# A second normalisation and expert choice in batches inside the last attention head

**Trace summary.** One profiled execution on the slowest core, in us unless ns is written; L12 is line 12 of the kernel. 1 busy time (PEld: TensorE's weight loads), 2 busy tenths in 40 slices (PEclk: granted clock), 3 DMA queues, 4 the chain that ended last, 5 costly groups with the idle time before them and its releaser, 6 DMA issues.

```text
span 1066.0 us, 24158 instructions
## 1 busy us (share of the span) xinstructions
PE 1015.5 (95%) x9522; PEld 812.8 (76%) x9522; DVE 695.2 (65%) x1335; ACT 461.5 (43%) x784; POOL 314.3 (29%) x226
## 2 busy tenths in 40 slices
PE   5999899999999999999999999999999965999996
PEld 5767786688678867976697769777976745899895
DVE  6799546854785478457645774577457676666664
ACT  5454335434443344335434543454345472334442
POOL 0000163215421522252224322612320002455542
PEclk9999999999999999999999999999999976999998
DMA  9666827772786277637853885378447599644442
GB/s 349 241 112 103 153 80 145 151 149 80 152 153 140 87 158 150 130 101 148 157 123 104 151 161 143 92 142 148 120 133 134 102 318 353 166 76 77 76 77 31
DMA packets 308885, 151.00 MB, mean 142 GB/s; under 512 B 276776, under 2 KB 297662, under 8 KB 307624
## 3 DMA queue, kind: packets, MB, share of 16 engines
q1 hardware_dynamic: 298600, 125.07, 52.7%
q0 software_dynamic: 10176, 24.39, 8.7%
HBM read 56.96 MB, written 23.61 MB: 76 GB/s over the span
## 4 chain that ended last, share of the span: by engine, by line
PE 85%; DVE 8%; DMA 3%; issue 2%; ACT 1%; POOLq 0%; POOL 0%; ACTq 0%; DVEq 0%; SPq 0%
PE ps L1148 59%; PE ps L1233 17%; PE ps L1238 9%; DMA arena<-arena 2%; DVE arena L832 1%; DVE arena L818 1%; DVE arena L808 1%; DVE arena L855 1%; ACT arena L608 1%; DVE arena L853 1%; DVE arena L873 1%; DMA arena<-yn_rows_dram,arena 1%; DMA arena<-in_x_dram 0%; PE ps L1286 0%; DMA out_dram<-arena 0%
## 5 line engine op out<-in xcount | busy, mean ns | idle before, releaser
L1148 PE MATMUL ps<-arena 128*128 128x169 f16 (+7 forms) x6570 | 709.2, 269 | 13.4 <-DVE arena L873 4.7
L1148 PEld LDWEIGHTS ps<-arena 128*128 128x128 f16 (+1 forms) x6570 | 529.7, 99 | 178.1 <-issue 5.7
L633 ACT ACTIVATE arena<-arena,shift 128x1354 f32<-128x1354 f32 x88 | 125.4, 1425 | 222.5 <-DVE arena L832 191.8
L1233 PE MATMUL ps<-arena 128*128 128x256 f16 x1848 | 216.3, 273 | 1.2 <-DMA arena<-arena 1.2
L1233 PEld LDWEIGHTS ps<-arena 128*128 128x128 f16 x1848 | 180.4, 98 | 26.0 <-DVE acc L844 1.5
L818 DVE CUSTOM_DVE_ANT_0 arena<-ps,arena 128x1354 f32<-128x1354 f32 x88 | 137.6, 1564 | 85.4 <-PE ps L1148 48.3
L608 ACT ACTIVATE arena<-ps 128x676 f16<-128x676 f32 (+4 forms) x132 | 99.4, 759 | 199.0 <-PE ps L1148 197.3
L608 ACT ACTIVATE arena<-arena 128x54 f16<-128x54 f32 (+5 forms) x222 | 155.3, 746 | 56.7 <-DMA arena<-arena 49.8
L526 POOL TENSOR_TENSOR arena<-arena,wscale 128x1024 f32<-128x1024 f32 x32 | 62.8, 1962 | 391.1 <-DMA arena<-in_L_ffn_W_dram 312.1
L873 DVE SCALAR_TENSOR_TENSOR arena<-ps,arena 128x678 f16<-128x678 f32 (+3 forms) x120 | 106.6, 897 | 99.7 <-ACT arena L608 99.7
L832 DVE TENSOR_TENSOR arena<-arena 128x1354 f16<-128x1354 f32 x88 | 137.4, 1562 | 0.0
(11 more groups left out here) (138 smaller groups left out, 328.9 us busy)
## 6 DMA issues: line engine op xcount, KB each, us to landing
arena<-in_L_ffn_W_dram SPq DMA_DIRECT2D x32, 512.0 KB, 4.6
w_split_dram<-arena POOLq DMA_DIRECT2D x32, 512.0 KB, 4.7
arena<-w_split_dram SPq DMA_DIRECT2D x8, 2048.0 KB, 11.0
arena<-in_adj_dram SPq DMA_DIRECT2D x1, 4062.0 KB, 17.3
arena<-arena SPq DMA_TRANSPOSE x217, 3.6
arena<-in_L_gnn_Wk_dram SPq DMA_DIRECT2D x4, 512.0 KB, 6.4
arena<-in_L_gnn_Wq_dram SPq DMA_DIRECT2D x4, 512.0 KB, 9.4
arena<-in_L_gnn_Wv_dram SPq DMA_DIRECT2D x4, 512.0 KB, 12.4
```

Of the source, the lines that this page charges most:

```text
L633: A.activation(prob[:, 0:N], logits, ACT.Exp, bias=shift[:], scale=1.0 / HALF, accum_out=col(sums, t)).then_inc(s["exp_done"], 1)
L1148: last = M.matmul(dst, lhs(a), rhs(b), start=start and n == 0, stop=stop and n == 2)
L1233: last = M.matmul(out_ps, probT[:, i % 2, 0, c * P:(c + 1) * P], vo[:, b, c, :], start=c == 0 and b == 0, stop=False)
```

**Old kernel.**

- time, median of 3 (lowest to highest): 1067.15 us (1065.06 to 1067.41)
- the profiled execution's own time, and its span: 1067.87 us, 1066.0 us
- mean granted TensorE clock: 0.98
- busy: PE, DVE, ACT, POOL: 1015.5, 695.2, 461.5, 314.3 us
- memory traffic: 57.0 MB read and 23.6 MB written

**Reference program.**

```python
def layernorm(x): return (x - mean(x)) / sqrt(var(x) + 1e-5)

x = x + attention(layernorm(x))     # 1354 rows of 256, 8 heads, dense adjacency bias and mask
y = layernorm(x)
out = x + ffn(y)

def ffn(y):
    logits = y @ Wg + bg                              # 8 experts
    top, idx = top_k(logits - max(logits), 2)
    score = softmax(top)
    h = gelu(einsum('td,edf->etf', y, W1) + b1)       # 256 -> 1024, exact gelu
    o = einsum('etf,efd->etd', h, W2) + b2            # 1024 -> 256
    return sum over the 2 chosen experts of score * o
```

**Patch.** Tiles 0 to 5 are normalised a second time in two batches of three inside the last head (the root as a guess by GpSimd and one Newton step on VectorE), split in two parts on ScalarE and VectorE, and turned by the DMA queue in between the turns of the probabilities; tiles 6 to 10 follow in batches of two, two and one with ScalarE's root, and are turned on TensorE. The gates of tiles 0 to 2 stand between the last `attend`s, and the top two are taken in four groups. The ranks come in two parts, tiles 0 to 9 and tile 10, and the row in a block is worked out from the rank by a rounding add and no longer with integers. The row's place no longer shares memory with the normalised rows, so `row_hot` waits for no store. The rows are stored tile by tile by GpSimd's queue, once the last turn of probabilities has landed. Loads of experts 1 to 4 stand together after the last score; those from expert 5 on wait for the first two gathers. VectorE makes `block_id` itself. The rest of the diff is renamed semaphores and another layout of the arena.

```diff
+EARLY = 6
+BATCHES = ((0, 3), (3, EARLY), (EARLY, 8), (8, T - 1), (T - 1, T))
 
...
-        rank = ps[:, 7, 0:(T + 1) * E].rearrange("p (t e) -> p t e", e=E)
+
+        GLOG = ((0, 3, 7), (3, EARLY, 4), (EARLY, T - 1, 7), (T - 1, T, 4))
...
+            def row_turn(t):
+
+                sp.wait_ge(s["ynsp_lo"], t + 1)
+                sp.dma_start_transpose(ynT[:, t, :, :, :].rearrange("p s f n -> p (s f) n"),
+                                       ynsp[:, t, :, :].rearrange("p s d -> p (s d)")).then_inc(y_turned[t // 3], 16)
+
             sp.wait_ge(s["proj_done"], GROUPS * h + 12)
-            expert_in(0)
             for t in range(T):
                 turn(h, t)
+                if t == 0:
+                    sp.wait_ge(s["logits_done"], T * h + 1)
+                    expert_in(0)
                 if t == 2:
                     sp.wait_ge(s["piece_stored"], 16 * 4 * E)
                     sp.dma_start(wg_sb, Wg.rearrange("(f p) e -> p f e", p=P)).then_inc(s["gate_in"], 16)
                     sp.dma_start(bgbc, bg.partition_broadcast(P)).then_inc(s["gate_in"], 16)
-            expert_in(1)
-            expert_in(2)
-            yn_tiles = ynsp.rearrange("p t s d -> p t (s d)")
-            for a, b in ((0, 5), (5, T)):
-                sp.wait_ge(s["ynsp_lo"], b)
-                sp.dma_start(yn_rows[a * P:b * P, :].rearrange("(t p) d -> p t d", p=P), yn_tiles[:, a:b, :]).then_inc(s["yn_stored"], 16)
-            sp.dma_start(yn_rows[NP:N + P, :], yn_tiles[0:N + P - NP, 0, :]).then_inc(s["yn_stored"], 16)
-            sp.wait_ge(s["acc_done"], T * H + 1)
-            sp.dma_start(b2bc, b2.partition_broadcast(P)).then_inc(s["b2_loaded"], 16)
+                    sp.dma_start(b2bc, b2.partition_broadcast(P)).then_inc(s["b2_loaded"], 16)
+                if t == 6:
+                    row_turn(0)
+                if t == 7:
+                    row_turn(1)
+                    row_turn(2)
+            for k in range(3, EARLY):
+                row_turn(k)
+            sp.wait_ge(s["logits_done"], T * H)
+            for e in range(1, 5):
+                expert_in(e)
             experts_in(range(3))
-            for e in range(3, 5):
-                expert_in(e)
             sp.wait_ge(s["base_ready"], T)
             for rows, view in token_rows(out, acc[:, :, :]):
                 sp.dma_start(rows, view).then_inc(s["base_stored"], 16)
...
+            expert_in(5)
             experts_in((3,))
-            expert_in(5)
-            experts_in((4,))
             x_turn(2)
             expert_in(6)
+            experts_in((4,))
...
-            for k in range(2):
-                pool.wait_ge(s["block_hot_ready"], k + 1)
-                gp.tensor_tensor(block_id[:, k, :, :], block_hot[:, k, :, :],
-                                 ids[:, 0:T].unsqueeze(2).to_broadcast([P, T, BLOCKS]), ALU.mult).then_inc(s["block_id_ready"], 1)
+            for n, (a, b) in enumerate(((0, 3), (3, EARLY))):
+                pool.wait_ge(s["var2_done"], n + 1)
+                gp.tensor_tensor(rstd[:, a:b], std[:, a:b], minus_half[:, 0:b - a], ALU.pow).then_inc(s["guess2_done"], 1)
+            pool.wait_ge(s["turned_lo"], 16 * T * H)
+            for t in range(T):
+                pool.wait_ge(s["ynsp_lo"], t + 1)
+                rows = ynsp[:, t, :, :].rearrange("p s d -> p (s d)")
+                gp.dma_start(yn_rows[t * P:(t + 1) * P, :], rows).then_inc(s["yn_out"], 16)
+                if t == 0:
+                    gp.dma_start(yn_rows[NP:N + P, :], rows[0:N + P - NP, :]).then_inc(s["yn_out"], 16)
 
...
+            def root(n, a, b):
+
+                act.wait_ge(s["var2_done"], n)
+                A.activation(std[:, a:b], std[:, a:b], ACT.Sqrt, scale=1.0 / (S_X * S_X)).then_inc(s["std2_done"], 1)
...
-                    A.activation(std[:, 0:T - 1], std[:, 0:T - 1], ACT.Sqrt).then_inc(s["std2_done"], 1)
+                    if last and t == 6:
+                        for k in range(3):
+                            row_scaled(k)
+                            row_hi(k)
+                    if last and t == 8:
+                        for k in range(3):
+                            row_base(k)
+                    if last and t == 9:
+                        for k in range(3, EARLY - 1):
+                            row_scaled(k)
+                            row_hi(k)
...
 
-            for t in range(T + 2):
-                if t == 5:
-                    act.wait_ge(s["var2_done"], 2)
-                    A.activation(std[:, T - 1:T], std[:, T - 1:T], ACT.Sqrt).then_inc(s["std2_done"], 1)
-                if t < T:
-                    act.wait_ge(s["yn_ready"], t + 1)
...
-                if t >= 2:
-                    act.wait_ge(s["ynT_done"], t - 1)
-                    copy(ynT[:, t - 2, :, :, :].rearrange("p s f n -> p (s f n)"), ynT_ps[(t - 2) % 4], 1.0).then_inc(s["ynT_ready"], 1)
+            row_scaled(EARLY - 1)
+            row_hi(EARLY - 1)
+            A.activation(act_dummy[:, 1:2], zero[:], ACT.Sqrt)
+            root(3, 6, 8)
+            for t in range(6, 8):
+                row_scaled(t)
+                row_hi(t)
+            for t in range(3, EARLY):
+                row_base(t)
+            root(4, 8, 10)
+            for t in range(8, 10):
+                row_scaled(t)
+                row_hi(t)
+            row_base(6)
+            row_T_out(6)
+            row_T_out(7)
+            root(5, 10, 11)
...
+            def ln_newton(n, a, b):
+
+                w = rhalf[:, 0:b - a]
+                dve.wait_ge(s["guess2_done"], n)
+                V.tensor_tensor(w, rstd[:, a:b], rstd[:, a:b], ALU.mult).then_inc(s["newton2_step"], 1)
+                dve.wait_ge(s["newton2_step"], 3 * n - 2)
+                V.tensor_tensor(w, w, std[:, a:b], ALU.mult).then_inc(s["newton2_step"], 1)
+                dve.wait_ge(s["newton2_step"], 3 * n - 1)
+                V.tensor_scalar(w, w, -0.5 * S_X, 1.5 * S_X, ALU.mult, ALU.add).then_inc(s["newton2_step"], 1)
+                dve.wait_ge(s["newton2_step"], 3 * n)
+                V.tensor_tensor(rstd[:, a:b], rstd[:, a:b], w, ALU.mult).then_inc(s["rstd2_done"], 1)
+
...
+            def top_two(g):
+
+                a, b, bank = GLOG[g]
+                dve.wait_ge(s["gates_done"], b)
+                V.scalar_tensor_tensor(glog[:, a:b, :], glog_ps(a, b, bank), 1.0 / (S_X * S_W), bgbc.unsqueeze(1).to_broadcast([P, b - a, E]),
+                                       ALU.mult, ALU.add).then_inc(s["glog_ready"], 1)
+                dve.wait_ge(s["glog_ready"], g + 1)
+                for t in range(a, b):
+                    V.max(top8[:, t, :], glog[:, t, :]).then_inc(s["top8_ready"], 1)
+                dve.wait_ge(s["top8_ready"], b)
+                for t in range(a, b):
+                    V.max_index(idx8[:, t, :], top8[:, t, :], glog[:, t, :]).then_inc(s["idx_ready"], 1)
...
+            def place(n, a, b, ranks):
+
+                dve.wait_ge(s["rank_done"], n)
+                V.tensor_tensor(pick[:, :, a:b, :], one[:, :, a:b, :], ranks.unsqueeze(1).to_broadcast([P, 2, b - a, E]), ALU.mult).then_inc(s["place_step"], 1)
+                dve.wait_ge(s["place_step"], 2 * n - 1)
+                V.tensor_reduce(rankp[:, :, a:b], pick[:, :, a:b, :], AX.X, ALU.add).then_inc(s["place_step"], 1)
+                dve.wait_ge(s["place_step"], 2 * n)
+                V.tensor_scalar(floor[:, :, a:b], rankp[:, :, a:b], 0.5 - P // 2, FLOOR, ALU.add, ALU.add).then_inc(s["floor_ready"], 1)
+                dve.wait_ge(s["floor_ready"], n)
+                V.tensor_scalar(block_e[:, :, a:b], floor[:, :, a:b], FLOOR, None, ALU.subtract).then_inc(s["block_e_ready"], 1)
+                V.scalar_tensor_tensor(neg_row[:, :, a:b], floor[:, :, a:b], FLOOR, rankp[:, :, a:b], ALU.subtract, ALU.subtract).then_inc(s["neg_row_ready"], 1)
...
+                    if last and t in (6, 9):
+                        row_vars("2", t - 6, t - 3, EPS * S_ACC * S_ACC)
+                    if last and t in (7, 10):
+                        row_lo(3 * (t // 3) - 6)
+                        row_lo(3 * (t // 3) - 5)
                     if t == 3 and not last:
                         rows_var(h + 1)
...
+                    if last and t in (6, 9):
+                        n = t // 3 - 1
+                        ln_newton(n, 3 * n - 3, 3 * n)
+                        ln_bias(n, 3 * n - 3, 3 * n)
+                        ln_base(n, 3 * n - 3, 3 * n)
+                    if last and t == 7:
+                        row_lo(2)
                     if t == 7 and not last:
                         rows_lo(h + 1)
                     if last and t == 8:
                         dve.wait_ge(s["wg_hi"], 1)
                         V.scalar_tensor_tensor(wg_s[:, 1, :, :], wg_sb, S_W, wg_s[:, 0, :, :], ALU.mult, ALU.subtract).then_inc(s["wg_lo"], 1)
                 if last:
+                    row_vars("2", 6, 8, EPS * S_ACC * S_ACC)
                     gather_rows(h, T - 3)
```

(163 more changed lines are left out.)

274 lines of the change are left out of this document (133 added, 141 removed).

**Forecast.** The prediction took one serial chain through VectorE to set the 24.7 us from last attention product through gather; -2.4 - 2.3 + 0.5, near -4.2 us, gave 1063.0 us, range 1058 to 1066.

**Outcome.** New time over old: 1.0049, so close to no change.

The kernel with the change takes 1073.27 us (median of 20 runs, 1069.81 to 1076.65), the kernel before 1067.45 us (20 runs, 1065.06 to 1071.64). The ratio is 1.0049 with a 95% interval of 1.0038 to 1.0060: slower by about 5.2 us by the ratio; the medians differ by 5.8 us. The profiled execution has a span of 1071.6 us where the kernel before had 1066.0.

A forecast was written before the change was run, and what follows sets the result against it.

The forecast's parts named there:

- The chain gets shorter, by 2.4 us up to the last gates and by 2.3 us from there on.: Last attention product to gather: 10.4 us to the gates becomes about 8, then 14.3 us becomes about 12.
- The prediction's reading of VectorE's backlog: Before tile 10's late sum: VectorE's pause fills, so the sum starts some 3 us later than it could.
- I allow 0.5 us for a later last product.: Last attention head: new row work mostly hides in VectorE's and ScalarE's pauses, delaying the last product by 0.5 us.
- The gather should keep about its 5.93 us.: Gather before the first expert block: its length stays about 5.93 us, with loads at 387 to 405 GB/s throughout.
- the strongest way to a slower kernel: Before the gather: row stores queue behind 8 MB of loads, release some 890, about 1070 us; slower had chance 0.08.
- What follows is unchanged.: Expert stage after the gather: claimed to take the same time as before, so no term in the sum.
- the same megabytes only move by a few microseconds: Loads from the last attention product to the gather: same bytes at 387 to 405 GB/s, shifted a few microseconds.

The follow-up runs named there:

- both repairs: The kernel after, with expert 0 and b2 loaded behind the last head's turns and experts 2 to 4 once row stores landed: 1079.19 us, ratio 1.0098.

**Why the prediction was wrong.**

The prediction forecast 1063.0 us (1058 to 1066) with a chance of 0.80 of faster; the change made the kernel slower, 1073.27 against 1067.45 us (ratio 1.0049, interval 1.0038 to 1.0060).

**The main cause.** The chain of small operations became shorter by 3.8 us, as it was meant to, but what the change did to the transfers beside it cost more: 2.9 us in front of the chain, where two loads made the turns of probabilities slow, 3.7 us behind it, where the gather waited for the last row store, and 2.2 us in the blocks of experts. From the last attention product to the first dozen microseconds of the experts the DMA engines have little to spare. In the kernel before they are busy at shares of 0.96, 1.02, 1.00, 0.86 and 0.92 in the five stretches of 10 us from 860 to 910, at up to 405 GB/s: loads of experts of 2 MB each, the row stores, b2, the output's base and the gathers. The change starts the loads of experts 1 and 2 8.1 us later (866.27 instead of 858.15), and puts 3 MB, expert 0 and b2, where turns of probabilities are due.

What shows that the bytes count: with the loads of expert 0 and b2 taken out of the attention head, the first gathered block came 1.3 us sooner than in the kernel before (98.7 against 100.0 us, from the head's first turn), and the rest took 181.3 instead of 173.4 us, for a total of 1075.46, which is 7.0 us above the kernel before on the same chip. The same kernel with the loads of experts 5 to 7 cut from 2 MB to 8 KB each (their blocks computed with another expert's weights) took 1068.14, with a rest of 174.0, which is 0.9 us above the kernel before on its chip. Six megabytes less is some 6 us less. Even so it is only level with the kernel before (ratio 1.0003, interval 0.9989 to 1.0017), which does carry them: with the loads cut the gather was released 3.4 us sooner than there (90.7 against 94.1 us), but took 7.35 us instead of 5.93. The bytes of these three loads are thus not the whole of what ate the gain.

Part of the price of a late load is TensorE's clock. In the kernel with the two loads taken out of the head, TensorE stopped for 3.37 us in front of the third block, and the 144 products behind the stop took 13.50 us where 10.77 us are usual, at a granted clock of 0.66 in that stretch of 10 us: 3.37 us of pause cost 6.1 us, most of the difference between the two rests.

**The ledger** of the two profiled executions, 1066.0 and 1071.6 us, in the order of time:

| part | before | after | difference |
|---|---|---|---|
| to the last head's first turn | 792.61 | 793.50 | +0.89 |
| to the end of the last attention product | 69.37 | 72.29 | +2.92 |
| from there to the tokens | 24.39 | 20.57 | -3.82 |
| tokens to the start of the gather | 0.29 | 3.99 | +3.70 |
| gather, to the first block on TensorE | 5.97 | 5.64 | -0.33 |
| rest | 173.37 | 175.61 | +2.24 |

The first line is no effect of the change that the runs could show: a build of the kernel before that differed only in later loads began the same head at 795.11.

**The chain gets shorter, by 2.4 us up to the last gates and by 2.3 us from there on.** Right, and somewhat less than forecast: the last product to the last gates took 8.8 instead of 10.4 us, from there to the tokens 11.7 instead of 14.0 us, 3.82 us in all instead of 4.7. The prediction's reading of VectorE's backlog held as well: tile 10's sum starts at 869.34, 3.55 us after its product ended, where 3 us were estimated.

**"I allow 0.5 us for a later last product."** This step failed, in its size and in its reason. It was 2.92 us. The prediction weighed only the row work on VectorE and ScalarE against their pauses, and that weighing was right: with the two loads behind the turns again and all row work in place, the last product came at 69.6 us from the first turn, against 69.4 in the kernel before. The loads did it. One turn of probabilities beside the load of expert 0 took 8.44 us instead of 3.85, and TensorE stopped for 1.62 us. The kernel before with nothing but that load moved to the same place had its last product 2.3 us later and took 1070.21 against 1068.48 us (ratio 1.0013, interval 1.0004 to 1.0022). The diff showed the move; the prediction's sum had no term for it.

**"The gather should keep about its 5.93 us."** Right, 5.60 us, but its release was not. The prediction named the row stores queued behind 8 MB of loads as the strongest way to a slower kernel, with a release at some 890, gave it 0.08 in all, and put 1070 us on it. This is what came: released at 890.35, after a last store of 128 KB that took 16.27 us from issue to landing. The Trainium skill says in "DMA: Bandwidth & Descriptors", section "Issuing engines are not separate DMA queues", that transfers issued by different engines run on the same DMA engines and interleave. The trace agrees: GpSimd's eleven row stores of one size took from 2.2 to 16.8 us to land; the first, issued 1.7 us ahead of SyncE's loads, took 2.2 us, and those issued from 867.9 on, behind the loads' first issue, 11.6 us or more. But it was not the whole of it either: with the loads of experts 3 and 4 held back until the stores had landed, the gather waited for the tokens alone and was released 3.4 us sooner, and the kernel took 1074.65 us, no less than the change: its gather took 7.27 us and the part behind it 178.2 instead of 175.6 us.

**"What follows is unchanged."** This step failed as well. The prediction saw 387 and 405 GB/s in the passage and concluded that "the same megabytes only move by a few microseconds". The part after the first block grew by 2.24 us in the change, with pauses of 0.70 and 1.62 us in front of blocks where the kernel before has one of 0.88 us. In the ledger this term alone does not turn the sign: without it the change would still be slower, by the late product and the wait for the store. But it is the step that kept the repairs from paying. Wherever one of these two or both were removed and the loads of experts 5 to 7 stayed in place, the first block came sooner and the part behind it grew by more: 178.2 us with a first block at 100.8, 181.3 with 98.7, 185.0 with 97.7, against 175.6 with 102.5 in the change.

**What stays open.** That bytes cost time is shown by leaving them out in a kernel with the shorter chain. The kernel before was not run without the same loads, so what the shorter chain is worth once they are gone is not known; nor were they left out of the change as it stands. That another order of the same bytes would make the change a gain was not found. Loading experts 5 to 7 later, one at a time, cost the kernel before 6.8 us (1073.62 against 1066.84) and left the change with its two loads put back at 1072.94, level with it. Loads 1 and 2 ahead of the row turns of tiles 3 to 5, where the kernel before has them in time, were not tried. The change also gives the DMA engines work that TensorE had before, the turning of the rows of tiles 0 to 5. Between 862 and 866, with three of these turns under way, the engines' share is 0.85 at 171 GB/s, where the kernel before has 1.02 at 436 GB/s. These turns stand in every variant with the shorter chain, and what they cost was not measured. Nor was the share of the pauses that comes from the queue's order of waits, and not from the bytes, taken apart: with both repairs made, one pause of 8.62 us stood behind a wait for a load in SyncE's queue.

**What to carry to other kernels.**

Where a compute engine idles beside DMA engines at a share near 1, the idle time may already be in use: price a shorter chain there also by the bytes that still have to land before the next stage, and ask at what time each large load starts before and after. A change that moves a load needs a term in the sum for the small transfers beside it, since those are what the compute engines wait for. When one wait is removed and the time stays, add up the part behind it: here it grew by as much or more each time that the large loads stayed in their places.

**What the runs showed of the hardware.**

- A turn of 11 blocks of 128 x 128 in float16 took 3.5 to 4.1 us in the last head of the kernel before, where no large load stands beside it, and 8.44 and 8.74 us beside a 2 MB load from memory, in the kernel after and in the kernel before with that load moved; beside the 1 MB load of b2 it took 6.98 us.
- Three 2 MB loads, one at a time in the middle of the expert stage, where the DMA share is 0.4 to 0.55 without them, cost the kernel before 6.8 us. They were not alike: the pauses of TensorE were at most 0.43 us near the first, 0.97 us near the second and 3.64 us near the third, and with the shorter chain 0.44, 1.14 and 2.83 us. Near the third, SyncE waited up to 8.2 us for the gather of a later block. The same loads where the kernel before has them, at the start of the expert stage, cost it hardly anything: it has one pause of 0.88 us there.
- A store of 128 KB in GpSimd's queue landed after 2.2 us at best and 16.8 us at worst, beside loads in SyncE's queue. The last store took 16.27 us with loads of 8 MB issued ahead of it, 14.24 us with 11 MB, 13.15 us with 5 MB and at most 10.1 us with 4 MB, so the amount in front does not set it alone. The Trainium skill says in "DMA: Bandwidth & Descriptors", section "Queues, rings and completion order", that each DMA engine goes round between the queues that have work, a packet at a time; no run here separates that from other shares of a store's time.
- TensorE was granted 0.50 to 0.52 in the passage (the lower of its two levels, 1.2 GHz) after it had been nearly idle, in both kernels, and was back at 1.00 in the stretch from 900 in the kernel before and at 0.95 in the kernel after.
- A pause among the blocks of experts was followed by slower products. After 3.37 us without work (the change with its two loads out of the head), 3.64 us (the kernel before with three loads spread) and 8.62 us (the change with both repairs), 144 products took 13.50 us, 144 took 13.47 us and 72 took 7.20 us, where 10.77 and 5.47 us are usual, and the granted clock of the stretch was 0.66, 0.83 and 0.55. After 1.62 us in the change no slower products followed (26.83 us for 360, against 26.97 us in the kernel before).
